# Cross-attention on two batches per core: the audio side projected first, row statistics prepared ahead, and another order of the buffers

## The edit

- The audio side comes first, for both batches, chunk by chunk: each chunk of W_audio is used for batch 0 and then for batch 1, and the small matmul that sums the biases stands inside the first chunk of batch 1. Then follow the wv product, the text projections of both batches, and the scores of batch 0. The loads are put in that order, and batch 1's operands get buffers that are free at that time.
- The means of the weight rows are taken by ScalarE's accumulating copy, not by a VectorE reduction; VectorE rounds the first input chunk. Sums of squares are added by VectorE alone, not partly by GpSimd, and the sums and the spreading of the inverse deviation stand later in TensorE's order.
- The rows of wv are centred, and so is batch 1's residual, which removes the mean of the output rows of batch 1 in advance. ScalarE sums their squares. The last row block is computed in two halves of columns, each in a bank of its own. Its variance is completed on VectorE. The output scale and shift are copied to PSUM for the last finishing operations, and the scaling of batch 1's rows 0 to 2 goes to GpSimd. The last half is stored by ScalarE's DMA queue.
- The small tensors are allocated behind the large ones, so that the large ones start at multiples of 64 bytes.
- The warm-up has 10 matmuls, before 11.

The diff, cut to its core:

```diff
-    WARM_UP = 11
+    WARM_UP = 10
+    LEFT, RIGHT = slice(0, H // 2), slice(H // 2, H)
...
-        cols = sb("cols", [P, 6, KH])
-        b_sums, b_mean = sb("b_sums", [P, 2]), sb("b_mean", [P, 2])
...
+        cols = sb("cols", [P, 6, KH])
...
+        b_sums, b_mean = sb("b_sums", [P, 2]), sb("b_mean", [P, 2])
...
@@ SyncE
+            for c in range(KD):
+                sp.dma_start(wa_in[:, c, :], w_audio[c * P:(c + 1) * P, :]).then_inc(s_wa[c], DMA)
+                sp.dma_start(cT_in[:, c, :], ctx_cols[0, :, c * L:(c + 1) * L]).then_inc(s_cT0[c], DMA)
+                sp.dma_start(cT1_in[:, c, :], ctx_cols[1, :, c * L:(c + 1) * L]).then_inc(s_cT1[c], DMA)
...
@@ TensorE
+            project_audio(0, 0)
+            project_audio(1, 0, range(KH - 1), between=biases_summed_first)
             pe.wait_ge(s_bmean, 1)
-            project_as_cut(audio, s_cThi, s_cTlo, s_wahi, s_walo)
+            project_audio(1, 0, (KH - 1,))
+            project_audio(0, 1)
+            project_audio(1, 1)
+            project_audio(0, 2)
+            project_audio(1, 2)
+            wv_product(0)
+            wv_product(1)
+            sum_squares(audio, 0)
+            wv_product(2)
+            wv_product(3)
...
+            project_text0(0, between=spread_second)
+            for k in range(1, KH):
+                project_text0(k)
+            project_text1(0, lo_last=True)
+            project_text1(1)
             sum_squares(text, 0)
+            project_text1(2, range(KH - 1))
             spread(text, 0)
+            project_text1(2, (KH - 1,))
+            project_text1(3)
+            sum_squares(audio, 1)
             scores(0, 0)
+            spread(audio, 1)
...
+            for t in range(T - 1):
+                output(1, t)
...
+            for half, psum in ((LEFT, R[3]), (RIGHT, S[3])):
...
+                        last = nc.tensor.matmul(psum[:, 0:H // 2], l, r, start=(k == 0 and n == 0),
+                                                stop=(k == KD - 1 and n == 2))
+                last.then_inc(s_omm_last, 1)
@@ ScalarE
+            def first_audio_hi(c):
+                act.wait_ge(s_wa[c], DMA)
+                nc.scalar.activation(wa_hi[:, c, :], wa_in[:, c, :], ACT.Copy, scale=-1.0 / H,
+                                     accum_out=w_mean[:, c:c + 1]).then_inc(s_wamean, 1)
+                act.wait_ge(s_wamean, c + 1)
+                nc.scalar.activation(wa_hi[:, c, :], wa_in[:, c, :], ACT.Identity,
+                                     bias=w_mean[:, c:c + 1]).then_inc(s_wahi, 1)
...
+            def sum_squares_last(n, half):
+                t = T - 1
+                act.wait_ge(s_y_last, n + 1)
+                nc.scalar.activation(y_squares[:, t, half], y_of[1][:, t, half], ACT.Square,
+                                     accum_out=y_ssq[:, t + n:t + n + 1]).then_inc(s_yssq_last, 1)
...
+            for t in range(T):
+                residual_sum1(t)
+            minus_means1()
+            centre_residual1(0)
...
+            for t in range(T - 1):
+                sum_squares1(t)
+            sum_squares_last(0, LEFT)
+            sum_squares_last(1, RIGHT)
+            act.wait_ge(s_yout_last, 2)
+            act.dma_start(out[1, :, (T - 1) * H + H // 2:T * H], y_of[1][:, T - 1, RIGHT]).then_inc(s_stored, DMA)
@@ VectorE
+                if c == 0:
+                    dve.wait_ge(s_cT0[0], DMA)
+                    nc.vector.tensor_copy(cT_hi[:, 0, :], cT_in[:, 0, :]).then_inc(s_cThi_first, 1)
...
             for c in range(KH):
+                rest_text1(c)
+            add_biases(text, 0)
+            add_squares(text, 0)
+            add_squares(audio, 1)
             for c in range(KD):
+                norm(text, 0, c)
+            normed_lo(text, 0, 0)
+            norm(text, 0, 3)
+            for c in range(1, KH):
+                normed_lo(text, 0, c)
...
+            output_rows(1, 2)
+            finish1_whole(1)
+            output_rows_last(0, LEFT, R[3])
+            scale_last(0, LEFT)
+            output_rows_last(1, RIGHT, S[3])
+            scale_last(1, RIGHT)
             var_last()
-            centre_scale_last()
+            finish1_whole(2)
+            dve.wait_ge(s_yg_last, 2)
+            dve.wait_ge(s_yrs1, T)
+            finish1(T - 1, LEFT, s_yout_last)
+            finish1(T - 1, RIGHT, s_yout_last)
@@ GpSimd
+            def scale1(t):
+                pool.wait_ge(s_y, done(1, T, t))
+                nc.gpsimd.tensor_tensor(y_scaled[:, t, :], y_of[1][:, t, :], go_row, ALU.mult).then_inc(s_yg1, 1)
```

More of the change, by code:

```diff
@@ L176, in _ @@
         def _(sp):
[L178 to L185, removed]
@@ L242, in tile @@
                 return lambda k: three(left_hi[:, k, cols_t], left_lo[:, k, cols_t], right_hi[:, k, :], right_lo[:, k, :])
[L244 to L261, removed]
@@ L263, in project1, with project_audio @@
-            def project1(side, c, in_lo_made, lo_last=False, ks=None):
-                in_lo = lambda k: pe.wait_ge(in_lo_made, done(1, side.chunks, k))
-                of = tile(c, side.w_hi, side.w_lo, side.in_hi, side.in_lo)
+            def project_audio(b, k, cs=range(KH), between=lambda n: None):
+                in_hi, in_lo = ((cT_hi, cT_lo), (cT1_hi, cT1_lo))[b]
+                for n in range(3):
+                    if n == 0:
+                        if b == 1:
+                            pe.wait_ge(s_cThi1, k + 1)
+                        elif k == 0:
+                            pe.wait_ge(s_cThi_first, 1)
+                        else:
+                            pe.wait_ge(s_cThi, k)
+                        pe.wait_ge(s_wahi, k + 1)
+                    elif n == 1:
+                        pe.wait_ge((s_cTlo, s_cTlo1)[b], k + 1)
+                    else:
+                        pe.wait_ge(s_walo, k + 1)
+                    between(n)
+                    for c in cs:
+                        l, r = tile(c, wa_hi, wa_lo, in_hi, in_lo)(k)[n]
+                        last = nc.tensor.matmul(audio.banks[b][c][:, :], l, r, start=(k == 0 and n == 0),
+                                                stop=(k == KD - 1 and n == 2))
+                        if n == 2 and k == KD - 1:
+                            last.then_inc(audio.product_made, 1)
@@ new lines, in project_text0 @@
+            def project_text0(k, between=lambda n: None):
+                for n in range(3):
+                    between(n)
+                    if n == 0:
+                        pe.wait_ge(s_xThi, k + 1)
+                        pe.wait_ge(s_wthi, k + 1)
+                    elif n == 1:
+                        pe.wait_ge(s_xTlo, k + 1)
+                    else:
+                        pe.wait_ge(s_wtlo, k + 1)
+                    for c in range(KH):
+                        if k == 0 and n == 0:
+                            pe.wait_ge(audio.biased, done(1, KH, c))
+                        l, r = tile(c, wt_hi, wt_lo, xT_hi, xT_lo)(k)[n]
+                        last = nc.tensor.matmul(R[c][:, :], l, r, start=(k == 0 and n == 0),
+                                                stop=(k == KH - 1 and n == 2))
+                        if n == 2 and k == KH - 1:
+                            last.then_inc(text.product_made, 1)
@@ L267, in project1, with project_text1 @@
+            def project_text1(c, ks=range(KH), lo_last=False):
+                if c < KD and 0 in ks:
+                    pe.wait_ge(s_wvlo, c + 1)
+                elif 0 in ks:
+                    pe.wait_ge(audio.normed, KH)
+                of = tile(c, wt_hi, wt_lo, xT1_hi, xT1_lo)
                 if not lo_last:
-                    passes(R[c][:, :], side.chunks, side.product_made, of, ks or range(side.chunks), in_lo)
+                    passes(S[c][:, :], KH, text.product_made, of, ks)
@@ L269, in project1 @@
                     return
-                pe.wait_ge(s_xThi, done(1, KH, KH - 1))
-                for k in range(side.chunks):
+                for k in ks:
+                    pe.wait_ge(s_xThi1, k + 1)
                     hi_hi, hi_lo, lo_hi = of(k)
[L274 to L278, removed]
@@ L279, in project1 @@
-                last.then_inc(side.product_made, 1)
+                    nc.tensor.matmul(S[c][:, :], *hi_hi, start=(k == 0), stop=False)
+                    nc.tensor.matmul(S[c][:, :], *lo_hi, start=False, stop=False)
+                for k in ks:
+                    pe.wait_ge(s_xTlo1, k + 1)
+                    last = nc.tensor.matmul(S[c][:, :], *of(k)[1], start=False, stop=(k == KH - 1))
+                last.then_inc(text.product_made, 1)
             def sum_biases():
                 pe.wait_ge(s_bsums, 2)
-                nc.tensor.matmul(S[3][:, 0:2], ones[:, :], b_sums[:, :], start=True, stop=True).then_inc(s_btotal, 1)
@@ L286, in sum_squares @@
-            def sum_squares(side, b):
+                nc.tensor.matmul(R[3][:, 0:2], ones[:, :], b_sums[:, :], start=True, stop=True).then_inc(s_btotal, 1)
+            def sum_squares(side, b, ts=range(T)):
```

(224 more changed lines are left out.)

588 lines of the change are left out of this document (269 added, 319 removed).

## The program it belongs to

```python
text_p  = H_l @ W_text  + b_text            # 512x512 @ 512x512
audio_p = H_a @ W_audio + b_audio           # 512x384 @ 384x512
Q = layer_norm(text_p,  g1, beta1)          # over the 512 features
K = layer_norm(audio_p, g2, beta2)
V = audio_p
alpha = softmax(Q @ K.T / sqrt(512))
H_hyper = alpha @ V
H_hyper = H_hyper @ W_out + b_out
out = layer_norm(H_hyper + H_l, g_out, beta_out)
```

## The kernel as it stood

| | |
|---|---|
| device time, median of 3 runs | 133.87 us (133.67 to 133.99) |
| span of the profiled execution (slowest core) | 131.6 us (cores: 129.7 to 131.6) |
| TensorE busy, 550 matmuls | 118.4 us, 90% |
| VectorE busy | 92.8 us, 70% |
| ScalarE busy | 73.8 us, 56% |
| GpSimd busy | 58.9 us, 45% |
| chain that ended last, by engine | TensorE 82%, DMA 5%, GpSimd 4%, ScalarE 3%, VectorE 1% |
| TensorE waiting, in total | 3.4 us for ScalarE's first rounded weights, 1.0 us for the ones |
| granted TensorE clock, mean of the cores | 0.967 to 0.981 |
| DMA | 14.00 MB, mean 106 GB/s |

### Its profile

How to read it: one execution, slowest core, us unless ns; L and a number is a source line. 1 busy time by engine, 2 the same in 40 slices (tenths; PEclk the granted TensorE clock), 3 DMA queues, 4 the chain that set the end, 5 groups by cost and what they waited for, 6 DMA issues and landing times.

```text
span 131.6 us, 1619 instructions; the slowest of 8 cores (129.7 to 131.6 us)
## 1 busy us (share of the span) xinstructions
PE 118.4 (90%) x550; PEld 98.6 (75%) x550; DVE 92.8 (70%) x160; ACT 73.8 (56%) x140; POOL 58.9 (45%) x56
## 2 busy tenths in 40 slices
PE   6819999999999999999999999999999999999200
PEld 6717888888888788888889888888888888888100
DVE  0239868999999999992856722899952792238881
ACT  4054625998798799905259951690083704508710
POOL 2000000030868231699940335969449103942980
PEclk9999999999999999999999999999999999999975
DMA  3899999206999360001500000000002200030034
GB/s 110 128 377 361 280 319 334 87 0 211 357 177 291 57 271 5 0 0 19 220 0 0 5 0 0 0 0 2 0 5 80 80 0 0 20 139 0 34 126 159
DMA packets 5911, 14.00 MB, mean 106 GB/s; under 512 B 784, under 2 KB 1552, under 8 KB 5520
## 3 DMA queue, kind: packets, MB, share of 16 engines
q1 hardware_dynamic: 5904, 13.91, 34.0%
HBM read 11.81 MB, written 2.10 MB: 106 GB/s over the span
## 4 chain that ended last, share of the span: by engine, by line
PE 82%; DMA 5%; POOL 4%; ACT 3%; DVE 1%; POOLq 1%; issue 0%; DVEq 0%; SPq 0%
PE bank L236 57%; PE bank L258 16%; DMA xT_in<-in_x_cols 5%; PE bank L326 3%; PE bank L291 2%; POOL y_rstd L922 2%; POOL xT_in L928 2%; PE bank L299 1%; ACT k_squares L496 1%; PE bank L278 1%; POOLq L45 1%; PE bank L274 1%; PE bank L275 1%; DVE xT_in L713 1%; ACT xT_hi L430 0%; ACT wt_hi L437 0%
## 5 line engine op out<-in xcount | busy, mean ns | idle before, releaser
L886 POOL TENSOR_TENSOR q_squares<-q_squares 128x512 f32<-128x512 f32 x3 | 4.7, 1577 | 29.7 <-ACT q_squares L447 29.7
L466 ACT ACTIVATE probs<-bank,s_bias 128x512 f32<-128x512 f32 x8 | 5.5, 687 | 17.4 <-DVE s_bias L663 17.4
L236 PE MATMUL bank<-pT_hi,c_hi 128*128 128x512 f32 x36 | 14.4, 401 | 0.0
L236 PE MATMUL bank<-pT_hi,c_lo 128*128 128x512 f32 x36 | 14.1, 391 | 0.0
L236 PE MATMUL bank<-pT_lo,c_hi 128*128 128x512 f32 x36 | 14.0, 390 | 0.0
L236 PE MATMUL bank<-kT_hi,qT_hi 128*128 128x512 f32 x32 | 12.6, 395 | 0.0
L236 PE MATMUL bank<-kT_hi,qT_lo 128*128 128x512 f32 x32 | 12.5, 390 | 0.0
L236 PE MATMUL bank<-kT_lo,qT_hi 128*128 128x512 f32 x32 | 12.5, 390 | 0.0
L896 POOL TENSOR_TENSOR c_lo<-c_in,c_hi 128x384 fp32r<-128x384 f32 x8 | 10.1, 1286 | 1.3 <-ACT c_hi L430 1.3
L886 POOL TENSOR_TENSOR k_squares<-k_squares 128x512 f32<-128x512 f32 x3 | 3.9, 1299 | 13.1 <-ACT k_squares L447 13.1
L661 DVE TENSOR_REDUCE s_max<-bank 128x1 f32<-128x512 f32 x8 | 5.5, 686 | 5.9 <-PE bank L236 5.9
(11 more groups left out here) (136 smaller groups left out, 335.9 us busy)
## 6 DMA issues: line engine op xcount, KB each, us to landing
c_in<-in_ctx_rows SPq DMA_DIRECT2D x2, 768.0 KB, 6.6
q_raw<-in_w_text SPq DMA_DIRECT2D x4, 256.0 KB, 6.9
xT_in<-in_x_cols SPq DMA_DIRECT2D x4, 256.0 KB, 7.1
probs<-in_w_out SPq DMA_DIRECT2D x4, 256.0 KB, 9.2
xT_in<-in_x_cols SPq DMA_DIRECT2D x1, 1024.0 KB, 9.1
y<-in_x_rows SPq DMA_DIRECT2D x1, 1024.0 KB, 9.3
xT_in<-in_x_rows SPq DMA_DIRECT2D x1, 1024.0 KB, 5.0
out_rows<-y SPq DMA_DIRECT2D x4, 256.0 KB, 2.5
```

The source lines that it names most:

```text
L236: last = nc.tensor.matmul(psum, l, r, start=(k == 0 and n == 0), stop=(k == chunks - 1 and n == 2))
L466: nc.scalar.activation(probs[:, t, :], S[t][:, :], ACT.Exp, scale=SCALE, bias=s_bias[:, t:t + 1], accum_out=p_sum[:, t:t + 1]).then_inc(s_ ...
L886: nc.gpsimd.tensor_tensor(side.squares[:, 0, :], side.squares[:, 0, :], side.squares[:, c, :], ALU.add).then_inc(side.added, 1)
```

## A guess before measuring

TensorE, busy 90% of the span, was taken as the bound. Gains of 0.7 us ahead and 3.0 us behind made 3.7 us, less 0.6 us of waits: net 3.1 us, predicted 130.8 us, range 128.4 to 133.4.

## On the chip

The kernel now needs 5.2% less time.

The changed kernel takes 126.6 us (two executions, 126.16 and 126.97) where the kernel before took 133.9 us in the same runs: ratio 0.948, 95% interval 0.940 to 0.957, 7.3 us faster.

What follows compares the result with a forecast made beforehand.

Steps and rivals of the forecast that it cites:

- the gain ahead of the projections: Before the first projection: one ScalarE pass remains between input landing and first matmul, about 0.7 us less.
- the first twelve matmuls: Start of TensorE's stretch: they ran slowly before the change and were expected to run slowly again.
- The tail: From last matmul to last store: little more than a ScalarE square and the power stays serial; store about 3.0 us earlier.
- the last block's own steps: After the last matmul, before the change: last row block summed, scaled, given statistics, centred in 1.27 us, raised on GpSimd, finished.
- The loss inside: Before the first scores: VectorE has more work in a row, so TensorE waits 0.6 us.
- The rival: VectorE and ScalarE queues late at second text projection, text sums, first scores: 4.5 us lost, 134.7 us; slower given 0.13.
- Alignment at nothing: Starts of large tensors at multiples of 64 bytes: priced at no gain.

## Review

### Why the prediction was right on the side and wrong on the size

**The main cause.** The change gains 7.3 us (133.9 to 126.6). With only the tail put back the changed kernel took 128.9 us, so the tail is worth 2.3 us and the start with the order of the projections 5.0 us (2.7 and 4.2 by the ratios to the kernel before). The traces say the same: where the chain leaves TensorE for the last time, the changed kernel with the old tail stands at 112.5 us and the kernel before at 117.2 us, 4.7 us apart (medians of eight cores). All but 0.6 of these 4.7 us were lost before to two bounds in the first 31 us, one behind the other: chunks of x that landed late, and a VectorE row (means, rests, bias additions) that TensorE met at 26.5 to 27.0 us on cores where the first chunk of x had landed early. The row in its turn waits for later chunks of x. Taking away both in the kernel before, by laying x out in chunks (130.9 us) and by moving the weight means to ScalarE as well (129.9 us), brings that point to 113.1 us: 4.1 us are won without the new order of projections. The changed kernel gets around the same bounds by asking for the context first, summing on ScalarE, and needing x only after 72 + 36 matmuls. In it x still takes 12 us from issue to landing, and nothing waits.

**The step that failed: the gain ahead of the projections.** The prediction put it at 0.7 us, one ScalarE pass. Without saying so it kept the first input's landing at 8.02 us, though another input, the context, is now asked for first, and it took the first twelve matmuls as slow again. The context landed at 4.28 us and TensorE began at 5.21 us, not at 9.42 us: the term is 4.2 us between these two cores, 3.7 of them the landing and 0.5 the saved pass. The slow matmuls went too: 28 had taken 8.72 us behind a wait of 3.4 us, and now, without a gap, the first 15 take 3.94 us. Two readings could have warned of it: the same rows on the other cores of the kernel before, where the first input was taken at 5.14 to 8.10 us and the early cores ended late all the same; and the wait for VectorE's last weights' rest, up to 2.0 us on the early cores, which the slowest core does not show.

**The tail: right in size, in part by luck.** 3.0 us were forecast; from the last matmul to the end it is 3.0 us shorter (8.9 to 5.9), and putting the old tail back costs 2.3 us. GpSimd's power, which makes the inverse deviation of the last rows, starts 1.5 us behind the last matmul, where it started 4.5 us behind it. But the prediction listed the last block's own steps, centring in 1.27 us among them, as what stands in a row. The chain of before runs through GpSimd instead, which shifted and raised earlier rows (start us, us, what):

```profile
124.86 1.23 POOL xT_in L928
126.09 1.13 POOLq L45
127.22 0.70 POOL y_rstd L922
```

The last block's variance was there at 125.45 us and the centring was over at 126.65 us; the power waited for GpSimd until 127.2 us. By these rows a large part of the gain is that GpSimd no longer has these shifts ahead of the last power, which the prediction's sum did not name; the edits of the tail were not tried one by one.

**The loss inside: not there.** The prediction took off 0.6 us for TensorE waiting on VectorE before the first scores. The trace after has no such wait; the chain shows 0.1 us of idling in the whole stretch, which became 1.4 us shorter (slow first matmuls, as above). The rival, which summed such waits to 4.5 us and ended at 134.7 us, falls with it. The second half of VectorE's normalizing did take longer on the text side (1.2 us each, 0.78 before), but TensorE had other matmuls to do.

**Alignment at nothing: right.** With the small tensors back in front, the changed kernel took 126.69 us. The Trainium skill, page "SBUF — State Buffer", section "Operand start alignment", asks that an operand start at a multiple of its element size and says that this is about legality, not speed. The run adds that here starts at multiples of 64 bytes bought no time that could be measured (126.69 us without them, 126.6 us with them).

**Smaller parts.** Each weight chunk feeding both batches is worth about 0.8 us (with the two batches' audio projections apart the kernel took 127.44 us; the waits are 1.6 and 0.4 us on one of its slowest cores). Filling the gap ahead of the first projection in the kernel before, with 18 warm-up matmuls for 11, gave a ratio of 0.995 whose interval (0.990 to 1.001) includes 1: the slow first matmuls cost little while VectorE's row bound behind them. The 1.0 us between the kernel before with both bounds removed (129.9 us) and the changed kernel with the old tail (128.9 us) is smaller than the intervals of their ratios and is not assigned to anything.

### What to carry to other kernels

Read the start of a multi-core kernel on all its cores, not on the slowest alone: where early starters end no earlier, a second bound stands behind the first, and removing one alone shows only a part (here 3.0 us with the layout of x alone, 4.0 us with the means moved too). Ask first for what lands soon, or lay out the late input so that it lands soon, and give reductions over the weights to an engine that is idle while the rest is still under way. For the end, list what stands between the last matmul and the last store, move out of it all that does not depend on the last product, and look which engine's queue the last step waits for.

### What the runs showed of the hardware

The place of x in memory matters at a row distance of 8 KB. With its 2 KB rows one behind the other, the first chunk of x was taken at 4.47 to 5.83 us instead of 5.14 to 8.10 us over the eight cores, core 4 moved 231 GB/s from 3 to 10 us instead of 174, and the kernel before went from 133.7 (in that run) to 130.9 us with no other edit (ratio 0.977, 0.968 to 0.987). The three cores with the latest first chunk had moved 241 to 253 GB/s even so, so that their lateness is not a lack of bytes moved in that time. The Trainium skill, page "DMA: Bandwidth & Descriptors", section "🔬 Latency and other measured facts", tells of lower rates at large powers of two of the row pitch, in figures that begin at 512 KiB, and advises padding or contiguous tiles. The advice on contiguous tiles agrees with the run, at a far smaller pitch. Why the pitch matters here was not tried, nor was a padded pitch, and that the context lands early in the changed kernel because its rows are 6 KB apart is argued from this and not shown.

TensorE's granted clock can fall behind a wait in the middle of the work: on core 3 of the kernel before it was 0.57 in the 3.33 us behind a wait of 1.9 us, and 8 matmuls took 3.33 us there against 2.06 us on core 0, which had waited 1.3 us. On core 6 it did not fall behind 2.0 us.
